# Another order of issue within a chunk of the mamba scan, on TensorE and on VectorE

### What is the reference?

```python
def step(carry, inp):
    h, prev_Bx = carry
    x_t, B_t, C_t, a_t, dt_t, lam_t = inp
    Bx = jnp.einsum('bhp,bn->bhpn', x_t, B_t)
    ...
    h = ae * h + dte * (le * Bx + (1.0 - le) * ae * prev_Bx)
    y = jnp.einsum('bhpn,bn->bhp', h, C_t)
    return ((h, Bx), y)
...
y_heads = y_heads + x_heads * D[None, None, :, None]
y = y_heads.reshape(*y_heads.shape[:-2], D_INNER) * jax.nn.silu(z)
y = y @ out_proj_w
return y + residual
```

### Which lines change?

On TensorE, `decays` for the second half of chunk k+1 is issued ahead of `within` of chunk k, and `states` ahead of `skipped`. On VectorE, `carry` comes ahead of `decayed` of k+1, and `decayed` of k+2 comes behind `residual`. The instructions themselves, their shapes and their semaphores stay as they are.

```diff
                     def step(n, t, k, more):
                         v, v1 = t % 2, (t + 1) % 2
-                        within(k, v)
                         if more:
                             decays(k + 1, v1, (t + 1) % CH, 1)
+                        within(k, v)
+                        states(k, v, t)
                         skipped(k, v)
-                        states(k, v, t)
                         carried(k, v)
                         if more:
                             from_start(k + 1, v1)
...
                     def step(n, t, k, more):
                         v, v1 = t % 2, (t + 1) % 2
+                        carry(n, t, k)
                         if more:
                             decayed(k + 1, v1, 1)
-                        carry(n, t, k)
                         gate(n, t, k)
                         if more:
                             reached(k + 1, v1)
                         if more > 1:
                             products(k + 2, v)
+                        residual(t, k)
+                        if more > 1:
                             decayed(k + 2, v, 0)
-                        residual(t, k)
```

### Where does the old version spend its time?

One profiled execution on the slowest core, in us unless ns is written; L12 is line 12 of the kernel. 1 busy time (PEld: TensorE's weight loads), 2 busy tenths in 40 slices (PEclk: granted clock), 3 DMA queues, 4 the chain that ended last, 5 costly groups with the idle time before them and its releaser, 6 DMA issues. The chain is left out here.

```text
span 2927.4 us, 51497 instructions
## 1 busy us (share of the span) xinstructions
PE 2362.6 (81%) x15372; PEld 1668.7 (57%) x15372; DVE 1687.8 (58%) x2205; ACT 1199.7 (41%) x1402; POOL 1188.4 (41%) x899
## 2 busy tenths in 40 slices
PE   3089995998989889999997249998679917888868
PEld 1089994555546464646464149997455505555646
DVE  5922222667676767585767852222665595555557
ACT  1022222756575748466574112221224415454522
POOL 2034442656666657575665014443011023333300
PEclk8589996999999999999998669999889957888889
DMA  5257774000000000000000317775201101000001
GB/s 168 79 168 248 243 250 154 15 8 0 8 0 8 0 8 0 8 0 8 0 8 23 118 53 250 243 249 166 68 23 55 57 0 37 21 21 21 22 19 50
DMA packets 96381, 210.69 MB, mean 72 GB/s; under 512 B 9536, under 2 KB 63264, under 8 KB 83616
## 3 DMA queue, kind: packets, MB, share of 16 engines
q1 hardware_dynamic: 77856, 184.48, 18.0%
q0 software_dynamic: 18432, 25.18, 4.4%
HBM read 171.88 MB, written 41.94 MB: 73 GB/s over the span
## 5 line engine op out<-in xcount | busy, mean ns | idle before, releaser
L906 POOL TENSOR_TENSOR attn_total<-attn_total,attn_pr 128x1024 f32<-128x1024 f32 x128 | 317.1, 2477 | 29.1 <-ACT attn_pr L936 12.5
L931 ACT ACTIVATE attn_pr<-attn_pS 128x1024 f32<-128x1024 f32 x256 | 248.3, 1020 | 134.8 <-PE attn_pS L1003 134.6
L1013 PE MATMUL attn_pO<-attn_pr,attn_va 128*64 128x512 f32 x1024 | 258.0, 624 | 41.8 <-DVE attn_qk L831 40.9
L836 DVE RECIPROCAL attn_qk<-attn_pN 128x512 f32<-128x512 f32 x64 | 214.8, 3357 | 105.9 <-PE attn_pN L1022 105.9
L912 POOL TENSOR_TENSOR attn_rn<-attn_ss,const_minus_half 128x16 f32<-128x16 f32 x64 | 190.3, 2989 | 164.4 <-DVE attn_ss L804 163.9
L936 ACT ACTIVATE attn_pr<-attn_pr 128x2048 f32<-128x2048 f32 x128 | 245.2, 1915 | 10.8
L902 POOL TENSOR_TENSOR attn_total<-attn_pr 128x1024 f32<-128x1024 f32 x64 | 153.2, 2393 | 141.7 <-PE attn_pN L1022 99.5
L620 PE MATMUL moe_a_pH<-moe_a_xgT,moe_a_w 128*128 128x128 f32 x1536 | 184.9, 279 | 1.3 <-ACT moe_a_xgT L651 0.8
L620 PE MATMUL moe_b_pH<-moe_b_xgT,moe_b_w 128*128 128x128 f32 x1536 | 184.7, 279 | 1.3 <-ACT moe_b_xgT L651 0.8
L620 PEld LDWEIGHTS moe_a_pH<-moe_a_xgT,moe_a_w 128*128 128x128 f32 x1536 | 178.3, 195 | 1.9 <-issue 1.9
L620 PEld LDWEIGHTS moe_b_pH<-moe_b_xgT,moe_b_w 128*128 128x128 f32 x1536 | 178.1, 194 | 1.9 <-issue 1.9
(11 more groups left out here) (407 smaller groups left out, 5379.6 us busy)
## 6 DMA issues: line engine op xcount, KB each, us to landing
moe_a_w<-in_w SPq DMA_DIRECT2D x48, 1024.0 KB
moe_b_w<-in_w SPq DMA_DIRECT2D x48, 1024.0 KB
moe_a_w<-in_w SPq DMA_DIRECT2D x48, 256.0 KB
moe_b_w<-in_w SPq DMA_DIRECT2D x48, 256.0 KB
all_x<-x SPq DMA_DIRECT2D x16, 512.0 KB, 3.9
gz<-mamba_proj_gz SPq DMA_DIRECT2D x32, 256.0 KB, 2.0
mamba_scan_zg<-gz SPq DMA_DIRECT2D x16, 512.0 KB, 3.5
all_x<-in_x SPq DMA_DIRECT2D x8, 512.0 KB, 4.4
```

Of the source, the lines that this page charges most:

```text
L836: dve.reciprocal(rec, pN[:].rearrange("p (t n) -> p t n", t=GT)).then_inc(rec_ready, 1)
L906: pool.tensor_tensor(total[:], total[:], pr[:, b, :, j, :], ALU.add).then_inc(added, 1)
L931: act.activation(pr[:, p % 2, :, j, :], pS[:, j % 2], ACT.Tanh).then_inc(tanh_ready, 1)
L1013: last = pe.matmul(pO[DH * v:DH * v + DH, :], va[:, j, 2 * p + v, :], pr[:, p % 2, v, j, :], start=(j == 0), stop=(j == GT - 1))
```

### What were the times without the change?

| what | value |
|---|---|
| median of 3 runs | 2928.09 us |
| profiled execution: its time, its span | 2929.37 us, 2927.4 us |
| scan, from 2432.0 to 2798.6 us of the span | 366.6 us |
| busy in it: PE, DVE, ACT, POOL | 319.2, 209.3, 188.1, 131.2 us |
| mean granted clock in it | 0.84 |
| first and last start of `within`'s matmuls | 2435.4, 2795.8 us |
| granted clock from 2605.5 to 2608.0, 2608.0 to 2611.0, 2611.0 to 2614.7 us | 1.00, 0.90, 0.50 |

### What did the forecast say?

It took a loop of waits through four engines to bound the scan, with TensorE the bound afterwards. Saving 31 x 2.1 us, 66 us, gave 2862 us, with a range of 2842 to 2892 us.

### Did it help?

Run time went down by 2.7%.

| | before | after |
|---|---|---|
| median | 2927.57 us (2926.48 to 2928.87, 4 runs) | 2847.30 us (2845.87 to 2851.75, 4 runs) |
| profiled execution: its span | 2927.4 us | 2843.9 us |
| `within`, first to last start | 2435.4 to 2795.8 us | 2438.2 to 2712.9 us |
| mean chunk, that stretch over 31 | 11.63 us | 8.86 us |
| granted clock, 2440 to 2710 us | 0.82 | 1.00 |

The ratio is 0.9728, with a 95% interval of 0.9711 to 0.9745: 2.7% faster. The 31 intervals of the scan lost 360.4 - 274.7 = 85.7 us, and the whole span 83.5 us, so the gain lies in the scan.

A forecast was written before the change was run, and what follows sets the result against it.

The forecast's parts named there:

- A chunk becomes bound by TensorE: Scan: the gate no longer holds the projection; a TensorE-bound chunk takes what the one without a carry shows, 8.90 us.
- The saving of a chunk: Scan: 9.3 to 9.7 us a chunk against a mean of 11.6 us; 31 x 2.1 us is 66 us.
- count of a chunk: From the projection's end: decay unit 1.1, ScalarE 3.5, carry product 3.3, second matrix 5.2, gating 5.9, TensorE at projection 7.5 us.
- Taking the within products out of the chain, and the carry from behind ScalarE: Four-engine loop: decay unit issued first takes 1.94 us of within products out; carry runs during ScalarE's passes.
- Delaying the first matrix half behind the residual costs nothing: VectorE: first matrix moved behind the residual costs nothing, as its reader comes a chunk later.
- Slower at a low clock: Scan: clock does not rise with denser work, each chunk takes 13.4 us, about 2983 us; chance of slower 0.02.

### Why was the prediction right, and where its sum was too small?

**The main cause.** A chunk's order of issue made a chain of waits: TensorE's products within the chunk, then its decay unit, then ScalarE's two passes, then VectorE's second matrix half, the state and the gating, and only then TensorE's projection. So TensorE stood idle for about 1.55 us ahead of the projection in the chunks that carry a state (24 waits, 36.7 us in all), and with that idle time its granted clock fell, down to 0.50 (1.2 GHz), for the projection and the matmuls behind it. The change makes the gate end 1.6 us before TensorE asks for it. The wait goes (1.2 us in all are left), and the clock of the scan goes from 0.82 to 1.00 (2440 to 2710 us). The mean chunk goes from 11.63 to 8.86 us, and the kernel from 2927.57 to 2847.30 us.

**How much is clock.** With the old order in every engine and five unread matmuls put into the wait, the kernel took 2884.2 us against 2930.6, and the scan's clock was 0.99. So about 1.5 of the 2.7 per cent are the clock, and the remaining 1.2 the new order itself, in which the chain of waits no longer sets the length of a chunk. By chunks: 11.63, then 10.19 with the wait filled, then 8.86 us. The test the other way round agrees: with 2.9 us of unread reductions in the new order TensorE again waited 1.70 us, the clock was 0.78 and the kernel took 2986.6 us; with the five matmuls added it took 2902.6 us at a clock of 0.99. Without the matmuls, early in the scan, two projections in a row still ran at full clock behind waits of 0.72 and 1.71 us and were 10.64 us apart; later in the same scan, at a clock of 0.70, two in a row were 14.85 us apart. That recurring idle time brings the low clock, in either order, is thereby shown; that nothing else does is not, as the last section tells. By the Trainium skill, "TensorE: Matmul & The Clock Gate", section "What's actually happening", the throttled state is the default and activity releases it; these runs agree, with 0.99 and 0.78 for the same chain of work with and without filling.

**A chunk becomes bound by TensorE: right.** The prediction read the length of such a chunk off the one that carries no state, 8.90 us. After the change two matrix halves of carrying chunks are 8.91 us apart, and TensorE is busy for 258.9 of 270 us.

**The saving of a chunk: the step that was mis-sized.** The prediction took 9.3 to 9.7 us for the new chunk, 2.1 us saved and 66 us in all. The measured chunk is 8.86 us, which saves 11.63 - 8.86 = 2.77 us, 86 us in all. The trace already had the right number, 8.90 us at full clock, and the prediction added half a microsecond to it for no row. Its count of a chunk had the same half microsecond too much: it let the gate end 5.9 us after the projection before and TensorE come to the next one at 7.5 us, and the trace shows 5.3 and 6.9 us. The margin between the two, 1.6 us, was right. In that count the state's product had 1.3 us, as long as it took in the old order, and it took 0.42 us. The size of the chunk put the likeliest time at 2862 us, 15 us too high; the range, 2842 to 2892 us, held.

**Taking the within products out of the chain, and the carry from behind ScalarE: true, but not a sum.** The prediction counted both cuts as if both were needed. TensorE's half alone gave 2845.3 us, VectorE's half alone 2850.2 us, and the decay unit and the carry moved without the other two moves 2850.2 us, with ratios between 0.971 and 0.973 like the whole. Either half alone brings the gate in 0.6 us ahead of TensorE, both together 1.6 us, and what goes beyond the first is slack.

**Delaying the first matrix half behind the residual costs nothing: right.** With that move and that of the states undone together the ratio was 0.9726, against 0.9728 for the whole change; neither was undone alone.

**Slower at a low clock: did not come.** The prediction's slower outcome was that the clock would stay low and each chunk take 13.4 us. The clock of the scan was 1.00, with next to no waiting for the gate left; where a wait of 1.70 us was put back, a chunk did take 13.15 us.

### What carries over to other kernels?

Where TensorE waits once in a loop and the granted clock dips behind that wait, price the wait by the stretch of the same loop that has none, and take the length of that stretch as it stands; here 1.55 us of idle time went with 4 us of chunk (12.95 against 8.90 us). Aim an order of issue at one margin, that the last input comes before TensorE asks for it, and stop there, since a second cut adds nothing. A few unread matmuls in the wait are a cheap test that parts clock from dependency.

### What did the runs show of the hardware that was not expected?

The state's product on VectorE (256 elements a partition, both inputs in SBUF) took 1.27 us before, at the median of its 24 executions, and 0.42 us after; nothing in it was changed. GpSimd's product and the state's product in one chunk before:

```profile
2607.13 2.02 POOL L1769 TENSOR_TENSOR mamba_scan_xw<-mamba_xs,mamba_weight 128x512 f32 x1 [9.00 <-PE mamba_scan_p_y L1892]
...
2608.16 1.27 DVE L1961 TENSOR_TENSOR mamba_scan_state<-mamba_scan_state,mamba_across 128x256 f32<-128x256 f32 x1
```

The same product of GpSimd in a chunk after:

```profile
2594.51 1.05 POOL L1769 TENSOR_TENSOR mamba_scan_xw<-mamba_xs,mamba_weight 128x512 f32 x1 [4.85 <-PE mamba_scan_p_y L1892]
```

Before, GpSimd's product was issued at 2607.13 while VectorE's matrix half ran (2607.02 to 2608.25) and took twice its 1.05 us. VectorE's state product began at 2608.16 and ended at 2609.43, just after GpSimd's at 2609.15. Each reads as standing still until the other had finished. By the Trainium skill, "SBUF — State Buffer", section "Who interferes with whom", a VectorE instruction with two SBUF inputs contends with a GpSimd instruction that reads SBUF, and the shared ports are an exclusive lock; the trace agrees, with 1.27 and 2.02 us against 0.42 and 1.05. In the old order those 0.85 us lay on the way to the gate, and in the old order with the wait filled by matmuls they were still there (1.27 us). After the change the state's product comes while GpSimd is idle; it is now GpSimd's third product that runs beside VectorE's product into C and takes 2.03 us in place of 1.04, and the two come too late in the chunk to hold the gate. So the 0.85 us are probably part of the 1.33 us a chunk by which the old order with filling lost to the change; no run took them away alone.

One thing stays open. The profiled execution of the kernel with only the decay unit and the carry moved had projections of 3.44 and 3.66 us although the gate had ended before TensorE asked for it, and a mean clock of 0.95 from 2440 to 2710 us:

```profile
2489.86 3.44 PE L1900 MATMUL mamba_scan_p_so<-mamba_scan_wout,mamba_scan_yT 128*128 128x256 f32 x8
...
2500.39 3.66 PE L1900 MATMUL mamba_scan_p_so<-mamba_scan_wout,mamba_scan_yT 128*128 128x256 f32 x8
```

That execution took 2858.4 us, the other three of the same kernel 2849.3 to 2850.6 us. Single projections of this kind stand in other profiled executions too: one of 3.66 us with TensorE's half of the change alone, and three of 3.50 to 3.66 us with VectorE's half alone, of which this is one, with its gate over at 2631.70:

```profile
2632.30 3.66 PE L1900 MATMUL mamba_scan_p_so<-mamba_scan_wout,mamba_scan_yT 128*128 128x256 f32 x8
```

The next projection came 10.6 us later in place of 8.9. So the clock can dip without a wait for the gate. What brings it on wasn't found; the execution of the whole change that was profiled had no such dip.
